# The dense build's TensorE code as a loop over target blocks, and dense weights stored as whole lines

### What is the reference?

```python
# x (6250, 64); src, dst (206250,), dst sorted; edge_weight (206250,)
def conv(h, W_rel, W_root, b):
    return segment_sum(h[src], dst, 6250) @ W_rel + b + h @ W_root
def L0(x):
    return relu(conv(relu(conv(x, W1_rel, W1_root, b1)), W2_rel, W2_root, b2))
def L1(x):                                     # two rounds, Qw/Qb/Ww/Wb of each
    h = x
    for Qw, Qb, Ww, Wb in params:
        msg = leaky_relu(h @ Qw.T + Qb)[src] * edge_weight[:, None]
        agg = safediv(segment_sum(msg, dst, n), segment_sum(edge_weight, dst, n)[:, None])
        h = leaky_relu(concatenate([h, agg], 1) @ Ww.T + Wb)
        h = safediv(h, norm(h, axis=1, keepdims=True))
    return h
def L2(x):                                     # row, col = src, dst
    vals = dinv[row] * dinv[col]               # dinv = 1/sqrt(degree by row)
    spmm = lambda v: segment_sum(vals[:, None] * v[col], row, n)
    return (x + spmm(x)) @ W1.T + b1 + spmm(x * x) @ W2.T + b2
def L3(x):
    feat = concatenate([x[i], x[j] - x[i]], -1)   # i, j = the two rows of edge_index
    messages = relu(relu(feat @ W1 + b1) @ W2 + b2)
    return segment_sum(messages, j, n) / maximum(degree, 1)
x = layernorm(x + L0(x)); x = layernorm(x + L1(x))
x = layernorm(x + L2(x)); x = layernorm(x + L3(x))
```

### What does the change do?

TensorE's build is written as a loop. The first block stands alone; then an outer loop over chunks holds an inner loop of two turns over one block's code and the chunk's turning after it. So that the same code serves each block, the octets of a block use buffer sets 0, 1, 2, 1 and its groups use PSUM sets 0, 1, 2, ... with set 1 for the last; waits become sums of the loop's registers. Pair counts use one place in their bank, and ScalarE copies them to a small SBUF tile, from which VectorE reduces them. The shaped fields have one buffer instead of two, and VectorE copies the weights into it. Apart from that `w_d` is laid out as whole lines, one of 25088 bytes for each partition of a block, where a store wrote 49 runs of 512 bytes; a load takes 3584-byte runs, one for each target block, where it took one run of 14336 bytes.

```diff
+BLOCK_OCTS, BLOCK_GROUPS = 4, 16
+HOT_OF = (0, 1, 2, 1)
+SET_OF = tuple(g % 3 for g in range(BLOCK_GROUPS - 1)) + (1,)
...
-        w_d = dram("w_d", [QUADS, P, BLOCKS, QUAD * P])
+        w_d = dram("w_d", [BLOCKS, P, LINE])
...
-            shape_w = sb("shape_w", [P, 2, 2, HALVES, CAP])
+            shape_w = sb("shape_w", [P, 3, HALVES, CAP])
+            count_copy = sb("count_copy", [P, 2, OCT // 2 * CW])
...
                 sp.dma_start(a_d[b], a_line[:, b % 2, :]).then_inc(line_stored[b % 2], 16)
-                g, t = divmod(b, QUAD)
-                sp.dma_start(w_d[g, :, :, t * P:(t + 1) * P], w_line[:, b % 2, :].rearrange("p (k n) -> p k n", n=P))\
-                    .then_inc(line_stored[b % 2], 16)
+                sp.dma_start(w_d[b], w_line[:, b % 2, :]).then_inc(line_stored[b % 2], 16)
...
+        def last_on(order, n):
+            at = order[n % len(order)]
+            return max((m for m in range(max(0, n - len(order)), n) if order[m % len(order)] == at), default=None)
...
-                if c >= 2:
-                    dve.wait_ge(chunk_turned, c - 1)
+                if c >= 1:
+                    dve.wait_ge(chunk_turned, c)
+                v.tensor_copy(to[:, 2], two[:, :, 2, :].bitcast(F32))
...
-                if o >= HOTS:
-                    dve.wait_ge(group_built, (o - HOTS + 1) * PER_OCT)
-                ones_of = hot_c[:, o % HOTS, 0:OCT, :]
-                products = hot_c[:, o % HOTS, OCT:, :]
+                at_hot = HOT_OF[o % BLOCK_OCTS]
+                over = last_on(HOT_OF, o)
+                if over is not None:
+                    dve.wait_ge(group_built, (over + 1) * PER_OCT)
...
-                dve.wait_ge(block_counted, b + 1)
-                v.tensor_reduce(pair_counts[count_rows(b), b * CW:(b + 1) * CW],
-                                bank(7)[count_rows(b), 0:OCT // 2 * CW].rearrange("p (a n) -> p n a", n=CW),
+                dve.wait_ge(counts_copied, b + 1)
+                v.tensor_reduce(pair_counts[0:32, b * CW:(b + 1) * CW],
+                                count_copy[0:32, b % 2, :].rearrange("p (a n) -> p n a", n=CW),
                                 AX.X, ALU.add).then_inc(counts_kept, 1)
...
+                at_set = SET_OF[i]
+                of = acc[:, at_set * 2 * BANK:(at_set + 1) * 2 * BANK]\
                     .rearrange("p (h n) -> p h n", n=BANK)[:, :, 0:WG * 2 * CW]\
...
+                if i == PER_OCT * (BLOCK_OCTS - 1):
+                    act.wait_ge(block_counted, b + 1)
+                    if b >= 2:
+                        act.wait_ge(counts_kept, b - 1)
+                    nc.scalar.copy(count_copy[0:32, b % 2, :], bank(7)[0:32, 0:OCT // 2 * CW]).then_inc(counts_copied, 1)
...
             def turn(c):
                 pe.wait_ge(chunk_shaped, c + 1)
-                if c >= 1:
+                if not isinstance(c, int) or c >= 1:
                     pe.wait_ge(chunk_laid, c)
-                of = shape_w[:, c % 2, 0], shape_w[:, c % 2, 1], fetch[:, c % FETCHES, 1, :, 2, :].bitcast(F32)
                 for h in range(HALVES):
                     rows_of, nodes = slice(h * CAP, (h + 1) * CAP), slice(h * WPB, (h + 1) * WPB)
                     for k in range(3):
                         for j in range(HALVES):
                             at = k * P + j * WPB
-                            last = mm(bank(6)[rows_of, at:at + WPB], of[k][:, j, :], ident[:, nodes],
+                            last = mm(bank(6)[rows_of, at:at + WPB], shape_w[:, k, j, :], ident[:, nodes],
                                       start=True, stop=True)
                 last.then_inc(chunk_turned, 1)
 
-            def count_pairs(o):
-
-                b, half_oct = o // 4, OCT // 2
-                if o % 4 == 0 and b >= 2:
-                    pe.wait_ge(counts_kept, b - 1)
-                to = bank(7)[32 * (b % 2):32 * (b % 2 + 1), 0:half_oct * CW]
+            def count_pairs(b, o):
+
+                half_oct = OCT // 2
+                if o == 0 and (not isinstance(b, int) or b >= 1):
+                    pe.wait_ge(counts_copied, b)
                 for h in range(2):
-                    of = hot_c[:, o % HOTS, h * half_oct:(h + 1) * half_oct, :].rearrange("p a n -> p (a n)")
-                    last = mm(to, ones_b[:, 0:32], of, start=o % 4 == 0 and h == 0, stop=True, skip_group_check=True)
-                if o % 4 == 3:
+                    of = hot_c[:, HOT_OF[o], h * half_oct:(h + 1) * half_oct, :].rearrange("p a n -> p (a n)")
+                    last = mm(bank(7)[0:32, 0:half_oct * CW], ones_b[:, 0:32], of, start=o == 0 and h == 0, stop=True,
+                              skip_group_check=True)
+                if o == BLOCK_OCTS - 1:
                     last.then_inc(block_counted, 1)
+
+            def build_block(b):
+
+                first = isinstance(b, int) and b == 0
+                for g in range(BLOCK_GROUPS):
+                    o = g // PER_OCT
+                    if g % PER_OCT == 0:
+                        pe.wait_ge(hots_made, b * BLOCK_OCTS + o + 1)
+                        count_pairs(b, o)
+                    over = last_on(SET_OF, g + (0 if first else BLOCK_GROUPS))
+                    if over is not None:
+                        pe.wait_ge(group_laid, b * BLOCK_GROUPS + over + 1 - (0 if first else BLOCK_GROUPS))
+                    for k in range(WG):
+                        at, j = HOT_OF[o], g % PER_OCT * WG + k
+                        slots_of = [slice(h * CAP, (h + 1) * CAP) for h in range(HALVES)]
+                        to = [bank(SET_OF[g] * 2 + h)[:, k * 2 * CW:(k + 1) * 2 * CW] for h in range(HALVES)]
+                        for h, rows_of in enumerate(slots_of):
+                            mm(to[h], hot_s[rows_of, at, j, :], hot_c[rows_of, at, j:OCT + 3 * j + 1:OCT + 2 * j, :],
+                               start=k == 0, stop=True, skip_group_check=True)
+                        for part in (1, 2):
+                            for h, rows_of in enumerate(slots_of):
+                                last = mm(to[h][:, CW:], hot_s[rows_of, at, j, :], hot_c[rows_of, at, OCT + 3 * j + part, :],
+                                          start=False, stop=True, skip_group_check=True)
+                    last.then_inc(group_built, 1)
 
             pe.wait_ge(consts, 1)
             turn(0)
-            for g in range(GROUPS_W):
-                c, i = divmod(g, PER_CHUNK)
-                if i == 12 and c + 1 < WCH:
-                    turn(c + 1)
-                pe.wait_ge(hots_made, g // PER_OCT + 1)
-                if g % PER_OCT == 0:
-                    count_pairs(g // PER_OCT)
-                if g >= PSETS:
-                    pe.wait_ge(group_laid, g - PSETS + 1)
-                for k in range(WG):
-                    o, j = g // PER_OCT % HOTS, g % PER_OCT * WG + k
-                    slots_of = [slice(h * CAP, (h + 1) * CAP) for h in range(HALVES)]
-                    to = [bank(g % PSETS * 2 + h)[:, k * 2 * CW:(k + 1) * 2 * CW] for h in range(HALVES)]
-                    for h, rows_of in enumerate(slots_of):
-                        mm(to[h], hot_s[rows_of, o, j, :], hot_c[rows_of, o, j:OCT + 3 * j + 1:OCT + 2 * j, :],
-                           start=k == 0, stop=True, skip_group_check=True)
-                    for part in (1, 2):
-                        for h, rows_of in enumerate(slots_of):
-                            last = mm(to[h][:, CW:], hot_s[rows_of, o, j, :], hot_c[rows_of, o, OCT + 3 * j + part, :],
-                                      start=False, stop=True, skip_group_check=True)
-                last.then_inc(group_built, 1)
+            build_block(0)
+            turn(1)
+            with pe.Fori(1, WCH - 1) as c:
+                with pe.Fori(0, 2) as h:
+                    build_block(c * 2 + h - 1)
+                turn(c + 1)
+            with pe.Fori(0, 2) as h:
+                build_block(h + (2 * WCH - 3))
...
-                    sp.dma_start(w_pieces[:, i % W_SLOTS, :].rearrange("p (d s) -> p d s", d=PIECE)[:, :, 0:cols],
-                                 w_d[g, :, j * PIECE:(j + 1) * PIECE, 0:cols]).then_inc(w_here[i % W_SLOTS], 16)
+                    sp.dma_start(w_pieces[:, i % W_SLOTS, 0:nb, :],
+                                 w_d[g * QUAD:g * QUAD + nb, :, j * PIECE * P:(j + 1) * PIECE * P]
+                                 .rearrange("t p n -> p t n")).then_inc(w_here[i % W_SLOTS], 16)
...
-                        last = mm(bank(6 + n % 2)[half, 0:cols], table[:, s * D:(s + 1) * D],
-                                  w_pieces[:, i % W_SLOTS, d * QUAD * P:d * QUAD * P + cols],
+                        last = mm(bank(6 + n % 2)[half, 0:nb * P], table[:, s * D:(s + 1) * D],
+                                  w_pieces[:, i % W_SLOTS, 0:nb, d * P:(d + 1) * P],
```

(31 more changed lines are left out.)

### Where does the old version spend its time?

How to read it: one execution, slowest core, us unless ns; L and a number is a source line. 1 busy time by engine, 2 the same in 40 slices (tenths; PEclk the granted TensorE clock), 3 DMA queues, 4 the chain that set the end, 5 groups by cost and what they waited for, 6 DMA issues and landing times.

```text
span 3902.5 us, 97783 instructions
## 1 busy us (share of the span) xinstructions
PE 3290.7 (84%) x42158; PEld 2038.2 (52%) x42159; DVE 2549.1 (65%) x4318; ACT 1477.1 (38%) x3632; POOL 948.9 (24%) x922
## 2 busy tenths in 40 slices
PE   0566666766599987999998999988879999999999
PEld 0455555555454443444444434443357777777776
DVE  2877777777564648365667777732357777777777
ACT  0566666666555623120011000000024444444444
POOL 6111110100000011000000000000027777777776
PEclk7777787777789998999999999999989999999999
DMA  3688888888858886779998999899975555555553
GB/s 52 211 263 258 261 261 259 267 253 254 253 216 301 285 309 221 257 278 402 410 404 358 377 406 364 331 245 248 251 203 160 149 150 163 152 163 163 144 159 87
DMA packets 842346, 970.21 MB, mean 249 GB/s; under 512 B 349608, under 2 KB 766184, under 8 KB 814008
## 3 DMA queue, kind: packets, MB, share of 16 engines
q1 hardware_dynamic: 810200, 910.73, 69.6%
q0 software_dynamic: 31712, 53.16, 6.6%
HBM read 643.87 MB, written 241.22 MB: 227 GB/s over the span
## 4 chain that ended last, share of the span: by engine, by line
PE 62%; DVE 10%; DMA 9%; issue 8%; ACT 7%; POOL 3%; DVEq 0%; ACTq 0%; SPq 0%; POOLq 0%
PE acc L2687 9%; PE acc L2635 8%; PE acc L2763 7%; PE acc L2734 5%; PE acc L2642 4%; PE acc L2776 4%; DMA arena<-a_d 4%; DMA arena<-w_d 4%; PE acc L789 4%; PE acc L793 3%; ACT a_line L738 3%; ACT w_line L738 3%; PE acc L2748 3%; PE acc L2760 2%; PE acc L769 2%
## 5 line engine op out<-in xcount | busy, mean ns | idle before, releaser
L1907 POOL DMA_INDIRECT tab<-table_d,qT x735 | 750.4, 1021 | 1466.8 <-DMA table_d<-tab 1229.1
L2687 PE MATMUL acc<-arena,tab 128*64 128x512 f32 (+1 forms) x2548 | 613.0, 584 | 13.8 <-DMA arena<-w_d 12.2
L793 PE MATMUL acc<-hot_c,hot_s 64*128 64x50 bf16 x12544 | 465.3, 201 | 162.6 <-issue 162.5
L738 ACT CAST a_line<-acc 128x392 bf16<-128x392 f32 x784 | 434.5, 555 | 370.4 <-PE acc L793 369.1
L789 PE MATMUL acc<-hot_c,hot_s 64*128 64x100 bf16 x6272 | 458.0, 226 | 127.6 <-issue 77.3
L793 PEld LDWEIGHTS acc<-hot_c,hot_s 64*128 64x128 bf16 x12544 | 422.5, 108 | 172.1 <-issue 171.8
L2635 PE MATMUL acc<-arena,tab 128*128 128x512 bf16 (+1 forms) x1911 | 457.5, 382 | 49.9 <-DMA arena<-a_d 45.9
L789 PEld LDWEIGHTS acc<-hot_c,hot_s 64*128 64x128 bf16 x6272 | 345.4, 102 | 242.9 <-issue 163.4
L738 ACT COPY w_line<-acc 128x392 f32<-128x392 f32 x784 | 442.8, 566 | 0.0
L2687 PEld LDWEIGHTS acc<-arena,tab 128*64 128x64 f32 x2548 | 196.3, 139 | 343.3 <-issue 301.2
L2460 DVE SCALAR_TENSOR_TENSOR arena<-acc,arena 128x512 f32<-128x512 f32 (+2 forms) x301 | 191.3, 636 | 278.7 <-ACT arena L2075 274.9
(11 more groups left out here) (296 smaller groups left out, 4884.8 us busy)
## 6 DMA issues: line engine op xcount, KB each, us to landing
arena<-w_d SPq DMA_DIRECT2D x168, 1792.0 KB, 11.8
w_d<-w_line SPq DMA_DIRECT2D x49, 3136.0 KB, 17.3
arena<-a_d SPq DMA_DIRECT2D x168, 896.0 KB, 6.6
arena<-grid_d SPq DMA_DIRECT2D x168, 512.0 KB
a_d<-a_line SPq DMA_DIRECT2D x49, 1568.0 KB, 6.0
arena<-tgt_rows_d SPq DMA_DIRECT2D x84, 256.0 KB
tab<-table_d,qT POOLq DMA_INDIRECT x735
arena<-w_d SPq DMA_DIRECT2D x14, 448.0 KB, 3.6
```

The source lines that it names most:

```text
L738: ins = nc.scalar.copy(to[:, :, :, i * WG:(i + 1) * WG], of[:, :, m, 0:BLOCKS, :])
L793: last = mm(to[h][:, CW:], hot_s[rows_of, o, j, :], hot_c[rows_of, o, OCT + 3 * j + part, :], start=False, stop=True, skip_group_check=True)
L1907: pool.indirect_dma_start(fetched3[:, a % FETCH_SETS, u, :], None, table3_d, bass.IndirectOffsetOnAxis(fetch_idx[:, at[0], at[1]:at[1] + 1 ...
L2687: last = mm(bank(6 + n % 2)[half, 0:cols], table[:, s * D:(s + 1) * D], w_pieces[:, i % W_SLOTS, d * QUAD * P:d * QUAD * P + cols], start= ...
```

### How long did it take before?

| | before |
|---|---|
| time of the profiled execution, span of its trace | 3904.83 us, 3902.5 us |
| PE, DVE, ACT busy | 3290.7, 2549.1, 1477.1 us |
| build's products L793, L789, busy | 465.3, 458.0 us |
| idle before L793 and L789, put down to "issue" | 162.5, 77.3 us |
| ScalarE's copies L738 to w_line, a_line, busy | 442.8, 434.5 us |
| weighted means' products L2687, busy; idle before them for `w_d` loads | 613.0 us; 12.2 us |
| store of one `w_d` line set (3136 KB), of one `a_d` (1568 KB), median issue to landing | 17.3, 6.0 us |
| load of one `w_d` piece (1792 KB), median issue to landing | 11.8 us |

### What was predicted before the run?

No engine was full in the build; late code was taken to stall TensorE. 48 times (19.35 - 15.7) gave 175 us less, weight loads 15 us more: 3745 us, 3670 to 3880 in 8 of 10 cases.

### Faster or slower?

The edit saved 2.6% of the run time.

The changed kernel took 3805.4 us (median of 4 runs, 3783.7 to 3818.7) against 3903.1 us before: 0.974 of it, interval 0.9717 to 0.9764. The profiled run took 3808.97 us, with a span of 3806.7 us.

The account below looks back on a forecast made before the run.

Parts of the forecast that it names:

- the stalls without a named cause: TensorE's unexplained waits in the build, read as late code: 5.0 us a block, which a loop could remove.
- The rival by which the code comes again on each turn: TensorE's build loop refetches code and stalls up to 3.9 us in each of 48 turns: about 4090 us, one in five.
- the new block: Build of the dense lines: a block takes 15.7 us instead of 19.35, 48 times, 175 us less.
- the stores: Build: transfers at 15.1 us a block would come close to binding; whole-line stores should lower that.
- the loads: Weighted means: loading weights in 3584-byte runs may cost something, put at 15 us more.

### Why was the prediction right in direction and range, and 61 us too hopeful?

The forecast was 3745 us, 3670 to 3880, and 3805.4 us was measured: 98 us gained where 159 were forecast.

**Right: the stalls without a named cause were late code, and the loop removes them.** This is the main cause of the gain. From 300 to 900 us TensorE had stood 154.6 us for nothing that the profile shows while 100 packets of 16 KB brought its code; in the changed kernel the code queue moved nothing in that stretch and the stalls on the products were gone. That the code was late, and not something else that the loop changes, is seen in the landings of the packets in the trace of the kernel before: of TensorE's idle times in that stretch 61 were over 1 us long and had no releaser, and every one ended 1.2 to 1.6 us after a code packet had landed. A moment picked at random has a landing at that distance in 7 of 100 cases. With only the loop written out as straight code, and all else of the change kept, 103 code packets and stalls of up to 4.4 us returned and the kernel took 3884.8 us; the changed kernel, on another chip where the kernel before took the same time within 0.6 us, took 3796.3 us. Of 129 us gained there, about 88 belong to the loop. Against the loop with the old layout of the stores, which took 3778.1 us on the same chip as the straight code, it is 107 us. The Trainium skill (Runtime: NRT & Kernel Launch, Instruction fetch mechanics) gives TensorE room for 2048 instructions and, a few lines on, speaks of a window of two 16 KB blocks outside which a jump stalls. The trace fits the first and not the second: a block's code, which as straight code came in some 53 KB of packets, went round without a packet, with pauses of 0.3 us at most where the loop turns. That the room is 2048 instructions no run here shows. The rival by which the code comes again on each turn and each jump adds a stall, at 4090 us, is refuted.

**Wrong in size: the new block.** The step that failed is the term "new block 15.7 us", 48 times. It put 0.9 us on VectorE's 14.8 us of work, for one more copy and for buffers with less slack. The profiled runs of the changed kernel show 17.19 and 16.63 us, so the build gave back 105.2 us in the first of them, not 175. VectorE's own work was 15.2 us a block (530.8 us busy over 35 blocks). The smaller part of the miss lies there: beside the expected copy, 0.22 us for two blocks, the reduction of the pair counts, which the forecast left out, takes 0.82 us a block from the SBUF copy where it took 0.57 us from PSUM. The larger part is idle time of VectorE, 2.0 us a block, of which it waits 1.8 us for TensorE (63.6 us over 35 blocks): a give and take between the two. In the order 0, 1, 2, 1 a one-hot set is wanted again after two octets. Once in two blocks VectorE shapes the next chunk for some 4 us, TensorE runs out of tiles, and its granted clock falls to the lower level. The changed kernel in 4 us windows (busy us of TensorE, its weight loads, VectorE, ScalarE and GpSimd, then granted clock, DMA share, GB/s; a DMA packet counts where it starts, so a share can pass 1), with 1 us at the fall and at the rise of the clock:

```profile
520.00:524.00 4.00, 3.81 (x141) 2.98 (x134) 3.83 (x13) 4.00 (x11) 0.00 (x0) 0.70 1.19 496
524.00:528.00 4.00, 0.61 (x25) 0.50 (x26) 4.00 (x10) 2.28 (x6) 0.00 (x0) 1.00 0.94 401
528.00:532.00 4.00, 3.17 (x100) 2.38 (x100) 4.00 (x6) 3.01 (x8) 0.00 (x0) 0.65 0.73 307
532.00:536.00 4.00, 3.23 (x98) 2.72 (x96) 2.48 (x3) 2.93 (x8) 0.00 (x0) 0.50 0.00 0
536.00:540.00 4.00, 4.00 (x74) 3.17 (x70) 3.78 (x5) 0.92 (x4) 1.17 (x1) 0.57 0.59 245
...
529.00:530.00 1.00, 1.00 (x50) 0.94 (x44) 1.00 (x2) 1.00 (x3) 0.00 (x0) 0.61 0.95 401
...
539.00:540.00 1.00, 1.00 (x42) 0.73 (x42) 1.00 (x3) 0.01 (x1) 1.00 (x1) 0.77 1.06 439
```

and its timelines of TensorE and VectorE there (start, us, engine, what, idle before it and what ended that; L780 is TensorE's first product of an octet, L654 the tile that it needs, L649 VectorE's first tile of an octet, L805 a product that still reads the tile's buffer):

```profile
493.80 0.51 PE L780 MATMUL acc<-hot_c,ones_b 128*32 128x400 bf16 x2 [3.41 <-DVE hot_c L654]
...
517.67 0.22 PE L801 MATMUL acc<-hot_c,hot_s 64*128 64x100 bf16 x2 [1.08 <-ACT w_line L746]
...
527.94 0.51 PE L780 MATMUL acc<-hot_c,ones_b 128*32 128x400 bf16 x2 [3.39 <-DVE hot_c L654]
...
536.22 0.57 DVE L649 TENSOR_TENSOR hot_c<-iota_c,nums 128x800 bf16<-128x800 bf16 x1 [1.74 <-PE acc L805]
```

TensorE idles for 3.39 us behind VectorE while its granted clock stands at full speed. It resumes at 527.9 us, and from 529.2 to 539.4 us the clock is at half, 1.2 instead of 2.4 GHz. (The 0.70 of the first window is the end of a shorter stretch at half clock, 3.4 us, behind the wait of 1.08 us for ScalarE.) TensorE then falls behind, and at 536 us VectorE, which made it wait, waits 1.74 us for it. This is no single case: from 300 to 900 us such a wait for VectorE, of 3.4 to 3.5 us, stands 17 times, 34.1 us apart, one for two blocks; each was followed by 10.2 us at half clock, and 236 of the 600 us passed at half clock in all.

With a fourth one-hot set, and room made for it by one fetch buffer less, VectorE's wait from 300 to 600 us went from 30.9 us to none that is listed, the block to 15.35 us and the kernel to 3742.0 us. That is 54 us below the changed kernel on another chip, and 36 us below the loop with the old layout on the same chip. This run changes the buffers and with them the gaps and the clock, but the two can be told apart roughly: in a second profile of the changed kernel the stretch from 300 to 600 us ran at clock 0.91 with 16.2 us a block, against 17.1 us at 0.81 in the first profile, and with four sets it took 15.3 us at 0.92. So about half of the way from 17.1 to 15.3 us came at nearly the same clock, by the fourth set itself; the other half went with the clock. One profile of each stands behind this.

**Half right: the stores.** The forecast took the old 512-byte runs, at 15.1 us of transfer a block, as close to binding, and the whole lines as a guard against it. With the loop in the old layout ScalarE did wait 33.7 us for stores in 600 us and the transfers were full at 0.99, but the time was the same: 3799.6 against 3796.3 us on one chip, 0.9698 and 0.9692 of the kernel before, with overlapping intervals. So the whole lines guarded against nothing that shows in the time. Beside straight code the layout alone was worth 29 us (3896.0 against 3925.4 us). There the nameless stalls were 4.5 us a block against 5.0, which over 48 blocks is some 22 us of it. The loop leaves no such stalls to shorten, so the parts do not add up.

**Right in sign, twice too big: the loads.** 15 us were put on the 3584-byte runs; the weighted means grew by 7.3 us and their wait for the weights from 12.2 to 22.8 us. Over all profiles the means took 817 to 821 us with the old runs and 824 to 838 us with the new. The 8 us too many made up by chance for a little of what the block had too few; that the time still fell inside the range is owed to the range's width of 210 us.

### What carries over to other kernels?

Where an engine's gaps have no releaser and end just behind arriving code packets, try a loop whose body the engine can keep: here it removed them, and the same work written out cost 88 us. Lighter data traffic did not: at a DMA share of 0.65 instead of 0.83, with the whole lines alone, the stalls were still 4.5 us a block. Before forecasting that time as gained, look at which engine comes next and how bursty it is: here the block came near VectorE's mean load (15.2 us) only with buffers that ride out its longest burst. Where a loop fixes the order of the buffers and memory can be found, try as many sets as the order has places.

### What did the runs show of the hardware?

- Every one of 61 idle times of TensorE without a releaser ended 1.2 to 1.6 us after a 16 KB code packet had landed. As a loop, code of some 53 KB a block ran from 300 to 900 us without such a packet.
- An idle time of 3.39 us was followed, 1.3 us after TensorE resumed, by 10.2 us at half clock. Over the four runs of the changed kernel the mean granted clock and the time go together: 0.914, 0.916, 0.919, 0.927 with 3818.7, 3809.0, 3801.8, 3783.7 us. Before the change the runs on that chip lay within 3.4 us, after it within 35 us.
- Stores of `w_d` in 25088-byte runs landed in 13.9 us instead of 17.3, and the queue with both stores filled 69.0% of the stretch at 35 blocks instead of 78.1% at 31, 11.8 against 15.1 us a block.
- VectorE's reduction of 32x400 f32 to 32x50 took 0.82 us from SBUF and 0.57 us from PSUM.
